# Diagonal of the scores applied on VectorE after the transpose, level outputs as whole-array matmuls, one shared pair of tiles across three phases, and a new instruction order

### Which function is being tuned?

```python
x = x + 0.5 * ffn(layernorm(x), w1, w2, w3)
x = x + attn(layernorm(x), ...)
x = x + 0.5 * ffn(layernorm(x), w1, w2, w3)

# attention, for each head, over the time steps t:
Sk = Sk * gt[:, :, None, :] + k_t[..., :, None] * bw[:, :, None, :]
Sv = Sv * gt[..., None] + bw[..., None] * v_t[:, :, None, :]
s = jnp.einsum('bhd,bhdm->bhm', q_t, Sk) * SCALE
a = jax.nn.softmax(s, axis=-1)
o_t = jnp.einsum('bhm,bhmd->bhd', a, Sv)
# then o = o * rsqrt(mean(o*o) + EPS) * norm_w * sigmoid(gate);  o @ Wo
```

### What was edited?

- The scores' diagonal leaves TensorE: `first_scores` loses four 128x128 matmuls per unit. VectorE takes the diagonal of `As` as a row sum (`att`) and adds `XT0 * att` to the transposed scores. ScalarE copies only the odd half of `s0`; GpSimd writes zero to the other half.
- Each level's outputs are two matmuls with 128 weight columns and 128 moved columns, where they were eight of 32x32 (levels 1 to 16) or four of 64x64 (levels 32 and 64).
- `ident` and `xn` are shared by the phases. The first FFN normalises the attention's first rows; the attention phase normalises the second FFN's first rows in its last turn. The products of the last four heads read weights from the projection slots, and three heads of each go into the last turn.
- The first FFN quantises its third weight piece by piece between tiles; its first down product comes after the third up tile.
- The bank assignment and the order of all engines' lists are new.

```diff
                 def first_scores(done):
-                    for c in range(C):
-                        nc.tensor.matmul(ck_(bank["s0"], c), XT0[n % 2][:, c, :], ck_(AM[0], c), start=(c == 0),
-                                         stop=False)
                     for i in range(2):
                         last = nc.tensor.matmul(odd_targets(bank["s0"], i), XT[1][:, i, :], pair_columns(AM[1], i),
-                                                start=False, stop=(i == 1))
+                                                start=True, stop=True)
+                def diagonal_scores(done):
+                    for c in range(C):
+                        nc.vector.scalar_tensor_tensor(AM[0][:, c * P:(c + 1) * P], ck_(As, c), 1.0, ident[:, :],
+                                                       ALU.mult, ALU.mult, accum_out=att[:, c:c + 1]).then_inc(done, 1)
+                def add_diagonal(done):
+                    for c in range(C):
+                        nc.vector.scalar_tensor_tensor(st[:, c, :], XT0[u % 2][:, c, :], att[:, c:c + 1],
+                                                       ck_(bank["sT"], c), ALU.mult, ALU.add).then_inc(done, 1)
...
-                    tt(chunks(AM[0]), chunks(As), eye).then_inc(dve_early, 1)
+                    diagonal_scores(dve_early)
...
                     dve.wait_ge(pe_late, after(PE_LATE, "sT", u))
-                    nc.vector.tensor_reduce(nmx[:, :], chunks(bank["sT"]), AX.X, ALU.max,
+                    add_diagonal(dve_late)
+                    dve.wait_ge(dve_late, after(DVE_LATE, "sx3", u))
+                    nc.vector.tensor_reduce(nmx[:, :], st[:, :, :], AX.X, ALU.max,
                                             negate=True).then_inc(dve_late, 1)
...
-                    nc.scalar.activation(s[:, :], bank["s0"][:, :], ACT.Copy).then_inc(act_early, 1)
+                    nc.scalar.activation(level_one(s), level_one(bank["s0"]), ACT.Copy).then_inc(act_early, 1)
...
                 def outputs(l, done):
-                    parts = 4 if l <= 16 else 2
                     for i in range(2):
-                        for j in range(parts):
-                            held = slice(j * (P // parts), (j + 1) * (P // parts))
-                            into = near_targets(bank[f"a2_{l}"], l, i, j, parts)[held]
-                            last = nc.tensor.matmul(into, ck_(S[l], i)[:, held], near_odd(aT, i, j, parts) if l == 1
-                                                    else near_targets(Y[l], l, i, j, parts), start=True, stop=True)
+                        last = nc.tensor.matmul(pair_columns(bank[f"a2_{l}"], i), ck_(S[l], i),
+                                                odd_targets(aT, i) if l == 1 else pair_columns(Y[l], i),
+                                                start=True, stop=True)
...
+            def last_rows(c, *heads):
+                for j in heads:
+                    if j == C - 1:
+                        pe.wait_ge(dve_late, after(DVE_LATE, "og", UNITS - 1))
+                    mm = nc.tensor.matmul(last_bank[c][:, :], ck_(og[:, (UNITS - C + j) % (2 * C), :], c),
+                                          wo_last[j][:, :], start=(j == 0), stop=(j == C - 1))
...
             for c in range(C):
-                out_rows(UNITS - C + c, last_bank[c], 0, 1, 2, 3)
+                last_rows(c, C - 1)
...
-    ffn_phase(nc, True, a["x"], x1, ffn_w, wq_dram)
-    attention_phase(nc, x1, x2, a)
-    ffn_phase(nc, False, x2, out, ffn_w, wq_dram)
+        ffn_phase(nc, True, a["x"], x1, ffn_w, wq_dram, ident, xn, x_there, x1_stored)
+        attention_phase(nc, x1, x2, a, ident, xn, x1_stored, x2_stored)
+        ffn_phase(nc, False, x2, out, ffn_w, wq_dram, ident, xn, x2_stored, out_stored)
```

More of the change, by code:

```diff
@@ L44, with ffn_phase @@
 Q_EPS = 1e-8
-def ffn_phase(nc, first, x_in, x_out, w_t, wq_dram):
+def ffn_phase(nc, first, x_in, x_out, w_t, wq_dram, ident, xn, loaded, stored):
     with ExitStack() as ctx:
@@ L97, in ffn_phase @@
         wq_saved = sem("wq_saved")
-        groups = [(m, min(m + 3, MT)) for m in range(0, MT, 3)]
+        starts = [m for m in (0, 1, 2, 4, 7) if m < MT]
+        groups = list(zip(starts, starts[1:] + [MT]))
+        normed = [b + 1 for b in range(NB)] if not first else [b for b in range(NB + 1)]
+        if not first:
+            normed.pop()
         wq_full = [[sem(f"wq_full{i}{j}") for j in range(len(groups))] for i in range(3)]
@@ L176, in _ @@
                 sp.wait_ge(out_added, C * (b + 1))
-                sp.dma_start(rows(x_out, b), x_sb[:, b * C:(b + 1) * C, :]).then_inc(out_stored, 16)
-            sp.wait_ge(out_stored, 16 * NB)
+                sp.dma_start(rows(x_out, b), x_sb[:, b * C:(b + 1) * C, :]).then_inc(stored, 16)
             if first:
                 sp.wait_ge(wq_saved, 48)
+            else:
+                sp.wait_ge(stored, 16 * NB)
         @block.gpsimd
         def _(pool):
-            nc.gpsimd.memset(ident[:, :], 0.0).then_inc(consts_ready, 1)
-            nc.gpsimd.memset(ones[:, :], 1.0).then_inc(consts_ready, 1)
             nc.gpsimd.memset(eps_t[:, :], LN_EPS).then_inc(consts_ready, 1)
             nc.gpsimd.memset(mhalf[:, :], -0.5).then_inc(consts_ready, 1)
[L188 to L191, removed]
+            pool.wait_ge(consts_ready, 2)
+            if first:
+                nc.gpsimd.memset(ident[:, :], 0.0).then_inc(consts_ready, 1)
+                nc.gpsimd.memset(ones[:, :], 1.0).then_inc(consts_ready, 1)
+                pool.wait_ge(consts_ready, 4)
+                nc.gpsimd.affine_select(out=ident[:, :], in_=ident[:, :], compare_op=ALU.not_equal, fill=1.0, base=0,
+                                        pattern=[[-1, P]], channel_multiplier=1).then_inc(consts_ready, 1)
+            for b in range(len(normed)):
                 pool.wait_ge(stats_step, 2 * C * (b + 1))
@@ L266, in threshold, with quantise @@
                 dve.wait_ge(thr_step, s + 4)
[L268 to L277, removed]
+            def quantise(i, k):
+                piece = slice(k * FF, (k + 1) * FF)
+                dve.wait_ge(quantised, KT * i + k)
+                nc.vector.tensor_scalar(below[:, :], raw[i][:, piece], nthr[:, i:i + 1], None,
+                                        ALU.is_lt).then_inc(below_ready, 1)
+                dve.wait_ge(below_ready, KT * i + k + 1)
+                nc.vector.scalar_tensor_tensor(wq[i][:, piece], raw[i][:, piece], thr[:, i:i + 1],
+                                               below[:, :], ALU.is_gt, ALU.subtract).then_inc(quantised, 1)
             def hidden(b, m):
@@ L298, in add_output @@
                                                    ALU.mult, ALU.add).then_inc(out_added, 1)
-            norm_stats(0)
-            norm_apply(0)
+            if first:
+                norm_stats(0)
+                norm_apply(0)
             split_norm(0, 0)
@@ L304, in _ @@
             if first:
-                for i in range(3):
+                for i in range(2):
                     threshold(i)
-                    quantise(i)
+                    for k in range(KT):
+                        quantise(i, k)
+                threshold(2)
+                quantise(2, 0)
             for b in range(NB):
@@ L310, in _ @@
                     hidden(b, m)
+                    if first and b == 0 and 1 <= m < KT:
+                        quantise(2, m)
                     if m == 0 and b > 0:
                         add_output(b - 1)
-                    if b + 1 < NB:
+                    if b + 1 in normed:
                         if m == MT - 7:
@@ L317, in _ @@
                             norm_apply(b + 1)
-                        if m >= MT - 4 and m < MT - 2:
-                            split_norm(b + 1, m - (MT - 4))
+                    if b + 1 < NB and m >= MT - 4 and m < MT - 2:
+                        split_norm(b + 1, m - (MT - 4))
             add_output(NB - 1)
@@ L349, in up_half @@
             def up_half(b, m, which):
+                if not first and b == 0 and m in starts:
+                    pe.wait_ge(wq_full[which][starts.index(m)], 16)
                 for k in range(KT):
@@ L363, in up_tile @@
                 pair_free(("tile", b, m))
-                if not first and b == 0 and m % 3 == 0:
-                    for i in range(3):
-                        pe.wait_ge(wq_full[i][m // 3], 16)
                 up_half(b, m, 0)
@@ L374, in down_tile @@
                     pe.wait_ge(quantised, 2 * KT + ((m + 1) * HID - 1) // FF + 1)
+                if not first and b == 0 and m in starts:
+                    pe.wait_ge(wq_full[2][starts.index(m)], 16)
                 for c in range(C):
@@ L382, in down_tile @@
                 last.then_inc(down_done, 1)
-            pe.wait_ge(consts_ready, 5)
+            if first:
+                pe.wait_ge(consts_ready, 5)
             transpose_rows(0, 0)
@@ L401, in _ @@
                         up_tile(b, m)
+                        if first and b == 0 and m == 2:
```

(128 more changed lines are left out.)

361 lines of the change are left out of this document (153 added, 208 removed), and 6 rows, old and new, of the table bank.

### Where does the old version spend its time?

One profiled execution on the slowest core, in us unless ns is written; L12 is line 12 of the kernel. 1 busy time (PEld: TensorE's weight loads), 2 busy tenths in 40 slices (PEclk: granted clock), 3 DMA queues, 4 the chain that ended last, 5 costly groups with the idle time before them and its releaser, 6 DMA issues. The chain is left out here.

```text
span 2973.5 us, 52631 instructions
## 1 busy us (share of the span) xinstructions
PE 2855.9 (96%) x18758; PEld 1887.1 (63%) x18758; DVE 2166.2 (73%) x5236; ACT 1614.9 (54%) x3682; POOL 1339.5 (45%) x1999
## 2 busy tenths in 40 slices
PE   5999699999999999999999999999999999987999
PEld 3888466666655666666656666666666666655887
DVE  6553488888885888888868888887788888863553
ACT  3111377666665666666666666666666666640110
POOL 0000456555554555555545555555455555550000
PEclk7999899999999999999999999999999999998999
DMA  6100311111111121111111211110112111105000
GB/s 236 69 15 15 112 41 37 37 47 34 47 33 57 48 65 34 47 33 50 30 57 47 66 33 50 37 48 25 43 55 60 37 49 32 55 16 187 15 15 29
DMA packets 89668, 151.64 MB, mean 51 GB/s; under 512 B 9152, under 2 KB 30784, under 8 KB 89024
## 3 DMA queue, kind: packets, MB, share of 16 engines
q1 hardware_dynamic: 89408, 148.29, 15.7%
HBM read 127.02 MB, written 21.23 MB: 50 GB/s over the span
## 5 line engine op out<-in xcount | busy, mean ns | idle before, releaser
L731 POOL TENSOR_TENSOR s<-s,tmp 128x256 f32<-128x256 f32 (+1 forms) x448 | 350.1, 782 | 321.3 <-DVE tmp L1026 291.7
L731 POOL TENSOR_TENSOR Y<-aT,D 128x256 f32<-128x256 f32 x384 | 277.7, 752 | 393.6 <-ACT aT L943 393.6
L731 POOL TENSOR_TENSOR X<-S,D 128x256 f32<-128x256 f32 x384 | 279.3, 727 | 171.2 <-ACT S L894 169.4
L1100 DVE COPY_PREDICATED A<-mask,ps 128x256 f32<-128x256 int32 x448 | 233.9, 522 | 104.4 <-issue 95.0
L217 ACT ACTIVATE sig<-up_ps 128x512 f32<-128x512 f32 x88 | 52.7, 599 | 472.4 <-PE up_ps L356 472.4
L356 PE MATMUL up_ps<-h_hi,wq 128*128 128x512 f32 x704 | 284.0, 403 | 10.5 <-DVE wq L276 9.5
L1345 PE MATMUL ps<-hT,slot_v 128*128 128x512 f32 x512 | 281.1, 631 | 0.0
L356 PE MATMUL up_ps<-h_lo,wq 128*128 128x512 f32 x704 | 280.2, 398 | 0.0
L1345 PE MATMUL ps<-hT,slot_q 128*128 128x512 f32 x512 | 274.4, 618 | 0.0
L1069 DVE SCALAR_TENSOR_TENSOR acc_k<-ps,tap,acc_k 128x511 f32<-128x511 f32 (+2 forms) x192 | 143.2, 746 | 177.4 <-ACT acc_k L877 175.0
L1345 PE MATMUL ps<-hT,slot_k 128*128 128x512 f32 x512 | 266.1, 605 | 1.3 <-ACT beta L866 1.3
(11 more groups left out here) (187 smaller groups left out, 6808.0 us busy)
## 6 DMA issues: line engine op xcount, KB each, us to landing
slot_k<-in_wk_dram SPq DMA_DIRECT2D x64, 256.0 KB, 2.6
slot_w<-in_ww_dram SPq DMA_DIRECT2D x64, 256.0 KB, 2.6
slot_q<-in_wq_dram SPq DMA_DIRECT2D x64, 256.0 KB, 2.6
slot_v<-in_wv_dram SPq DMA_DIRECT2D x64, 256.0 KB, 2.7
wo<-in_wo_dram SPq DMA_DIRECT2D x64, 256.0 KB, 3.4
wq_dram<-wq SPq DMA_DIRECT2D x3, 2816.0 KB, 23.4
wq<-wq_dram SPq DMA_DIRECT2D x9, 768.0 KB, 12.5
raw<-in_w_dram SPq DMA_DIRECT2D x8, 704.0 KB, 10.7
```

The lines of the kernel that those rows point to most:

```text
L731: return nc.gpsimd.tensor_tensor(out, in0, in1, op)
L1100: nc.vector.copy_predicated(targets(A2, l), by_target(mask[l], l).bitcast(INT32), by_target(bank[f"a2_{l}"], l)).then_inc(dve_late, 1)
```

### What were the times without the change?

| | before |
|---|---|
| device time, median of 3 | 2978.7 us (2975.87 to 2978.82) |
| profiled execution, its time / its span | 2975.56 us / 2973.5 us |
| PE (TensorE matmul) busy | 2855.9 us, 96% of the span, 18758 instructions |
| PEld (weight load) busy | 1887.1 us (63%) |
| DVE (VectorE) busy | 2166.2 us (73%), 5236 instructions |
| ACT (ScalarE) busy | 1614.9 us (54%) |
| POOL (GpSimd) busy | 1339.5 us (45%) |
| stretch 1200 to 1242 us, mid-attention | PE 42.00 of 42.00, DVE 35.09, ACT 29.51, POOL 22.22; granted clock 1.00 |
| stretch 0 to 60 us, first FFN's start | PE 23.91 of 60; clock 0.74 |
| stretch 300 to 340 us, FFN to attention | PE 19.14 of 40; clock 0.74 |
| stretch 2680 to 2720 us, attention to FFN | PE 24.06 of 40; clock 0.75 |
| the same output matmuls, one unit to the next | 1241.08 to 1276.31 us: a period of 35.2 us |
| PE wait in the first FFN for `g_lo`, before its first down product | 8.5 us, once |
| products of the last four heads, at the attention's end | 16.93 us for 32 records at 2676.88 us |

### What did the forecast say?

TensorE was taken to bound the attention phase. From 2978.7 us: minus 58 (diagonal matmuls), plus 5 (output matmuls), minus 53 (hand-overs), plus 10 (new waits), about 2883 us; range 2852 to 2928 us.

### Faster or slower?

Run time went down by 3.0%.

The kernel after takes 2887.48 us (median of 4, 2886.24 to 2890.3) against 2977.28 us before (2974.05 to 2978.82): a ratio of 0.9697, 95% interval 0.9686 to 0.9709, about 90 us less. The profiled executions have spans of 2888.6 and 2973.5 us.

The account below looks back on a forecast made before the run.

Parts of the forecast that it names:

- Four matmuls cost 0.90 us per unit and shorten the period directly: Attention, TensorE's list: removing the four diagonal matmuls saves 0.90 us per unit, 58 us over 64 units, if other engines keep up.
- The output matmuls gain nothing: Attention's level outputs: whole-array matmuls take about 0.89 us instead of 0.39 for two levels, neighbours shorten; 5 us lost.
- The hand-overs give 53 us: Between phases: waits at the attention's start, second FFN and first FFN shrink, last heads' products fill gaps; together about 53 us.
- The first FFN's 8.5 us wait: First FFN, ahead of its first down product: the 8.5 us wait should go.
- a wait of 19.4 us: Attention's start: rows normalised ahead should remove most of the 19.4 us wait.
- the second FFN's first transposes: Start of the second FFN: their 15.1 us wait should nearly all go.
- the last heads' products: Attention's end: three quarters of their 17 us move into gaps of the last turn, about 12 us.
- New waits cost 10 us: TensorE: an allowance of 10 us for new waits, with VectorE over 90% busy and the addition between scores and softmax.
- The strongest way to the other side: Attention: VectorE's chain sets the period; 128 us added less 53, about 3054 us; called unlikely, chance of slower 0.04.
- VectorE has 6 us idle per unit: Attention, kernel before: the prediction's reason for finding it unlikely that VectorE's chain sets the period.

### Why was the prediction right, and which steps missed?

The forecast was 2883 us, range 2852 to 2928; the kernel took 2887.5 us, 90 us less than before.

**The main cause.** Of the 85 us between the two profiled spans, 47 us lie in the attention's 63 turns from the first unit to the last, and 38 us at the hand-overs between the phases. The 47 us are the diagonal's four matmuls, 0.90 us of TensorE's list in each of 64 units, taken out together with a new order that gives VectorE's longer chain its time. Neither gives this alone. With the diagonal alone moved, in the old order, the kernel took 2998 us, 20 us more than before. With all the rest changed and the diagonal left on TensorE it took 2954 us, 24 us less: the stretches outside the 63 turns gave 45 us, and the turns themselves took 21 us more. Both together give 90 us less: in the new order the diagonal's move is worth 67 us, in the old one it costs 20 us.

**Four matmuls cost 0.90 us per unit and shorten the period directly.** This was the forecast of 58 us. The size was right: the period, the time of one unit, fell from 35.23 to 34.39 us, and with the matmuls put back it rose to 35.45 us. "Directly, as long as the other engines keep up" was too easy. After the scores are transposed, TensorE has other work for a while and then transposes the softmax's result. Between the two VectorE adds the diagonal and takes the maximum, and ScalarE takes the exponentials. From the start of the one to the start of the other the old list held 3.87 us of TensorE's work, and the chain with the additions needs 4.50 us. The new list holds 4.73 us. One projection moved into that stretch of the old list brought the 2998 us down to 2957 us, and its period to 34.69 us.

**The output matmuls gain nothing.** A loss of 5 us was forecast for making them whole-array ones. In the main right: changed alone in the kernel before they gave 2980 us against 2978 us (ratio 1.0009, interval 0.9999 to 1.0018). The small ones cost less themselves and stretch their neighbours: a projection ahead of two levels of them lasted 1.05 us from start to start, and 0.85 us ahead of the large ones. The Trainium skill's page "TensorEngine Tiling (Array Packing)", section "Tiling Modes", says that a change of tiling mode drains TensorE. The stretched neighbours, 0.20 us each, agree with it.

**The hand-overs give 53 us.** This is the term that was mis-sized: cut at the landmarks they gave 38 us (9.4, 9.3 and 19.6 us, less 0.7 us in the second FFN). The first FFN's 8.5 us wait went as forecast. The attention's start had a wait of 19.4 us, and I took most of it as gain; it gave 9.3 us. The wait fell to 3.8 us, but 6.2 us of that were lost again behind it. From the first transposes to the first products of the phase it took 6.9 us instead of 5.0 us, with a new wait of 3.3 us for the phase's small weights, which are still loaded only once it begins. Those products and the betas took 13.2 us instead of 10.9 us, at a mean granted clock of 0.83 where it was 1.00, and the rest up to the first copy of `aT` 41.4 us instead of 39.4 us. Removing the last thing waited for exposes the next. The attention's end gave 20 us where 27 us were forecast: the second FFN's first transposes now wait 1.6 us instead of 15.1 us, as forecast, but the rest of the stretch, for which I had put 12 us on the last heads' products, gave about 6 us. Of those products' 32 records 26 still come after the last copy of `aT`, and TensorE waits 2.7 us for VectorE among the last outputs.

**New waits cost 10 us.** About 6 us came, right in the order of size but by luck: at 0.84 us less, the 63 turns would have given 53 us, and they gave 47 us. None of the new waits comes in every unit, and none where it was feared, between scores and softmax. In the attention's first four turns there are no output products of earlier units yet, and TensorE now waits 2.1 us or more in each; together these turns take 137.1 us where they took 134.0 us. The boundaries between sequences, on the contrary, take 10 us less. The same VectorE operations cost far more where the order does not hide them.

**The strongest way to the other side** was VectorE's sum: 128 us on top. The sum was the wrong quantity. VectorE is 89% busy mid-attention now, near the forecast of over 90%, and TensorE does not stand. With four more VectorE operations per unit outside the chain, 1.12 us more busy time, the kernel took 2903 us, 15 us more than the kernel after, with VectorE 93% busy; they fell mostly into a gap of 1.16 us in which VectorE had waited for ScalarE. With the additions themselves doubled, inside the chain, it took 2947 us, 60 us more, though VectorE's busy time rose by only 0.64 us per unit: the chain itself had grown by 1.03 us. "VectorE has 6 us idle per unit" therefore was no argument against a loss; a comparison of the chain's length with TensorE's work beside it would have been one.

What stays open: how the kernel after would fare with the attention's small weights loaded earlier, what the changed hand-overs are worth in the old order, and what each of the other order changes is worth by itself. No run shows any of these; the hand-overs' share is read from the timelines alone.

### What carries over to other kernels?

When work leaves the engine that sets the period for one with idle time, do not add up busy times. Find the two points of the first engine's list between which the new work must happen, and compare the chain's length with the work that the list holds there; a new order that moves one item across may be the whole difference. Test a compound change by both halves: each alone, as the parts may be worth less than nothing without each other. And a wait that ends on one thing gives back only the time to the next thing that is late.

### What did the runs show of the hardware?

Splitting a VectorE operation is dear. Four additions of the diagonal over 128x128, which read PSUM, take 1.11 us; one operation of the same kind over 128x511, which reads PSUM too, takes 0.75 us. The Trainium skill's page "Perfetto Trace Analysis", section "Optimizing Scalar/DVE Operations", gives about 60 ns of overhead per VectorE instruction on SBUF and about 125 ns on PSUM, and names grouping as the remedy. The 0.36 us between one operation and four is near three times 125 ns, 0.38 us, an estimate from the page's figure, so the trace agrees.

The profiled length of a single operation does not show where its operand lies: one of the four is profiled at 339 ns, and the same operation with that operand on chip at 342 ns in the median. The diagonal's four row sums take 286 ns each and 80 ns more to read each sum out.

Small output matmuls by the dozen and a few whole-array ones cost TensorE the same here: 34 matmuls fewer per unit changed the period by 0.05 us.
